# Graph attention: one column of 128 rows in every second chunk is picked from the table in SBUF by one-hot products and masks

## The diff under test

In the three attention passes, one chunk of every two (94 chunks of a layer, 282 in all) issues 15 indirect DMAs instead of 16. Its last column of 128 rows is made on the chip: the whole table is loaded once a layer into SBUF, 98 rows on each partition; a source index is split into a partition and a place. A comparison of `miota` with the partition gives a one-hot matrix, which TensorE transposes and ScalarE copies back; seven float32 products of it with 448 columns of the table bring, for each edge, all 98 rows of its partition to PSUM; seven multiplications by a one-hot mask over the 98 places and one reduction over them on VectorE leave the wanted row in `g`. A pick is spread over two chunks: six products and four multiplications in the first, the rest in the second. The loops that call these, and the counts of the semaphores, are cut here.

```diff
+        where_all = sb("where_all", [P, NC, 2])
+        where = [sb(f"where{b}", [P, 2]) for b in range(2)]
...
+        tab_sb = view(nodebuf, 0, [[F, NT], [1, F]])
+        picked = view(nodebuf, NT * F, [[F, NT], [1, F]])
+        one_p = view(nodebuf, 2 * NT * F, [[1, P]])
+        one_e = view(nodebuf, 2 * NT * F + P, [[1, P]])
+        one_t = view(nodebuf, 2 * NT * F + 2 * P, [[1, NT]])
...
+        p_part = bank[4:6]
+        p_one = bank[4][:, 0:P]
...
+                if step < 3:
+                    eng.dma_start(tab_sb, table.rearrange("(p t) c -> p t c", t=NT)).then_inc(C["tab"], 16)
...
             def gather_pass(pass_):
-                with eng.Fori(1 if pass_ == 0 else 0, NI - 1) as i:
+                few = W - 1 if pass_ < 3 else W
+                for i in range(1 if pass_ == 0 else 0, 2):
                     for k in range(NB):
-                        gather_edges(pass_, i * NB + (pass_ * NC + k), k)
+                        gather_edges(pass_, i * NB + (pass_ * NC + k), k, few if i == 1 and k == 3 else W)
+                with eng.Fori(2, NI - 1) as i:
+                    for k in range(NB):
+                        gather_edges(pass_, i * NB + (pass_ * NC + k), k, few if k % 2 else W)
                 for k in range(NB):
-                    gather_edges(pass_, NC - NB + (pass_ * NC + k), k, cols(NI - 1, k) // SQ)
+                    gather_edges(pass_, NC - NB + (pass_ * NC + k), k, few if k == 1 else cols(NI - 1, k) // SQ)
...
+                def turned(i, j):
+
+                    if type(i) is int and i == 1 and j == 0:
+                        eng.wait_ge(C["tab"], 16 * (layer + 1))
+                    need(eng, C["one"], i * 4 + (layer * (PICKS + 1) + j - 2) * 2 + 2)
+                    need(eng, C["mul"], i * (2 * PARTS) + (layer * PICKS + j - 2) * PARTS)
+                    eng.transpose(p_one, one_p, ident[:, :]).then_inc(C["turn"], 1)
+
+                def parts(i, j, h):
+
+                    c = layer * PICKS + j - 2
+                    if h == 0:
+                        need(eng, C["one_e"], i * 2 + (c + 1))
+                    for t in range(0, 6) if h == 0 else range(6, PARTS):
+                        need(eng, C["mul"], i * (2 * PARTS) + (c * PARTS + t - 1))
+                        eng.matmul(p_part[t % 2][:, 0:PT * F], one_e, view(nodebuf, t * PT * F, [[1, PT * F]]), start=True, stop=True)\
+                           .then_inc(C["part"], 1)
+
-                def front(i, k):
+                def front(i, k, pick=False):
...
                     restart_row(b, c).then_inc(E["pr"], 1)
+                    if pick:
+                        parts(i if k > 1 else i - 1, 0 if k > 1 else 1, k % 2)
                     need(eng, E["adf"], n)
...
+                def pick_rows(i, j):
+
+                    c = layer * (PICKS + 1) + j - 2
+                    v = i * NB + (NB + 1 if j else 3)
+                    need(eng, C["one"], i * 4 + c * 2)
+                    tick(eng, "ticks")
+                    src = where_all[:, v, :] if isinstance(v, int) else where_all[:, bass.ds(v, 1), :].rearrange("p c k -> p (c k)")
+                    copy(where[j][:, :], src).then_inc(C["where"], 1)
+
+                def pick_turned(i, j):
+                    need(eng, C["turn"], i * 2 + (layer * PICKS + j - 1))
+                    copy(one_e, p_one).then_inc(C["one_e"], 1)
...
                 with eng.Fori(1, NI - 1) as i:
                     for k in range(NB):
+                        if k % 2 == 0:
+                            pick_turned(i, k // 2)
+                            pick_rows(i + k // 2, 1 - k // 2)
                         chunk(i, k)
...
+                def ones(i, j):
+
+                    need(eng, C["where"], i * 2 + (layer * (PICKS + 1) + j - 1))
+                    v_.tensor_scalar(one_t, miota[:, 0:NT], where[j][:, 1:2], None, ALU.is_equal).then_inc(C["one"], 1)
+                    v_.tensor_scalar(one_p, miota[:, :], where[j][:, 0:1], None, ALU.is_equal).then_inc(C["one"], 1)
+
+                def keep(i, j, h):
+
+                    c = layer * PICKS + j - 2
+                    for t in range(0, 4) if h == 0 else range(4, PARTS):
+                        need(eng, C["part"], i * (2 * PARTS) + (c * PARTS + t + 1))
+                        v_.tensor_tensor(picked[:, t * PT:(t + 1) * PT, :], view(p_part[t % 2], 0, [[F, PT], [1, F]]),
+                                         view(nodebuf, 2 * NT * F + 2 * P + t * PT, [[1, PT], [0, F]]), ALU.mult).then_inc(C["mul"], 1)
+                    if h:
+                        need(eng, C["mul"], i * (2 * PARTS) + (c + 1) * PARTS)
+                        v_.tensor_reduce(g[1 if j else 3][:, W // 2 - 1, F:2 * F], view(nodebuf, NT * F, [[1, F], [F, NT]]), AX.X, ALU.add).then_inc(C["row"], 1)
...
-                def chunk(i, k):
+                def chunk(i, k, pick=False):
                     logits(i, k)
+                    if pick:
+                        keep(i, k // 2, k % 2)
                     lead(i if k + 1 < NB else i + 1, (k + 1) % NB)
                     sums(i, k)
+                    if pick and k % 2:
+                        ones(i + k // 2, 1 - k // 2)
+                        need(eng, C["row"], i * 2 + (layer * PICKS + k // 2 - 1))
```

More of the change, by code:

```diff
@@ L54 @@
 HALF = NC // 2
+PICKS = 2 * (NI - 2)
+PARTS = 7
+PT = NT // PARTS
 ROUND = float(3 * 2 ** 22)
@@ L243, in build @@
         e_g = [[sem(f"e_g{k}{h}") for h in range(2)] for k in range(NB)]
+        C = {n: sem("c_" + n) for n in ("tab", "all", "where", "one", "turn", "one_e", "part", "mul", "row")}
         M = {n: sem("m_" + n) for n in (
@@ L614, in gathered @@
             last = min(W // 2, max(0, cols(NI - 1, k) // SQ - h * (W // 2))) * 16
+            if h and k % 2:
+                skipped = NI - 2
+                if pass_ == 3:
+                    before = 3 * ((NI - 1) * (W // 2 * 16) + last - skipped * 16)
+                    return before + (NI - 1) * (W // 2 * 16) + last if type(i) is int and i == NI - 1 else i * (W // 2 * 16) + before + W // 2 * 16
+                before = pass_ * ((NI - 1) * (W // 2 * 16) + last - skipped * 16)
+                if type(i) is int and i == NI - 1:
+                    return before + (NI - 1) * (W // 2 * 16) + last - skipped * 16
+                if type(i) is int and i == 0:
+                    return before + W // 2 * 16
+                return i * ((W // 2 - 1) * 16) + (before + W // 2 * 16 + (16 if k == 1 else 0))
             before = pass_ * ((NI - 1) * (W // 2 * 16) + last)
@@ L708, in _ @@
                     source(0, k - 1)
-                with eng.Fori(1, NI - 1) as i:
+                for k in range(NB):
+                    front(1, k, k > 1)
+                    source(1 - (k == 0), (k - 1) % NB)
+                    if k % 2:
+                        turned(1, k // 2)
+                with eng.Fori(2, NI - 1) as i:
                     for k in range(NB):
-                        front(i, k)
+                        front(i, k, True)
                         source(i - (k == 0), (k - 1) % NB)
-                front(NI - 1, 0)
+                        if k % 2:
+                            turned(i, k // 2)
+                front(NI - 1, 0, True)
                 source(NI - 2, NB - 1)
+                parts(NI - 2, 1, 1)
                 for k in range(1, NB):
@@ L909, in _ @@
                     chunk(0, k)
+                    if k == 1:
+                        if layer == 0:
+                            eng.wait_ge(C["all"], 1)
+                        pick_rows(1, 0)
                 with eng.Fori(1, NI - 1) as i:
                     for k in range(NB):
+                        if k % 2 == 0:
+                            pick_turned(i, k // 2)
+                            pick_rows(i + k // 2, 1 - k // 2)
                         chunk(i, k)
@@ L1244, in _ @@
             per_node()
+            eng.wait_ge(S["src"], 32)
+            row_p, row_t = (view(where_all, h, [[2, NC]]) for h in range(2))
+            lk(v_.tensor_copy(row_t, view(idx_all, W - 1, [[W, NC]])))
+            lk(v_.tensor_scalar(row_p, row_t, 1.0 / NT, 0.5 / NT - 0.5, ALU.mult, ALU.add))
+            lk(v_.tensor_scalar(row_p, row_p, ROUND, None, ALU.add))
+            lk(v_.tensor_scalar(row_p, row_p, -ROUND, None, ALU.add))
+            v_.scalar_tensor_tensor(row_t, row_p, -float(NT), row_t, ALU.mult, ALU.add).then_inc(C["all"], 1)
             for layer in range(3):
@@ L1313, in _ @@
                     chunk(0, k)
+                ones(1, 0)
                 with eng.Fori(1, NI - 1) as i:
                     for k in range(NB):
-                        chunk(i, k)
+                        chunk(i, k, True)
                 for k in range(NB - 1):
```

## What the kernel has to compute

```python
def _gat(x, edge_index, W, att_s, att_d, bias, heads, ch, neg_slope):
    n = x.shape[0]
    h = (x @ W.T).reshape(n, heads, ch)
    a_s = (h * att_s[None]).sum(-1)
    a_d = (h * att_d[None]).sum(-1)
    src, dst = (edge_index[0], edge_index[1])
    logits = jax.nn.leaky_relu(a_s[src] + a_d[dst], neg_slope)
    m = jax.ops.segment_max(logits, dst, num_segments=n)
    m = jnp.where(jnp.isfinite(m), m, 0.0)
    ex = jnp.exp(logits - m[dst])
    denom = jax.ops.segment_sum(ex, dst, num_segments=n)
    alpha = ex / (denom[dst] + 1e-16)
    out = jax.ops.segment_sum(alpha[:, :, None] * h[src], dst, num_segments=n)
    return out.reshape(n, heads * ch) + bias
```

## Where the time went without the edit

| what | value |
|---|---|
| median of 3 runs | 16712.08 us (16710.5 to 16712.87) |
| profiled execution, its time | 16712.33 us |
| its span | 16709.9 us |
| GpSimd busy | 12581.0 us (75%), 13328 instructions |
| VectorE busy | 9734.4 us (58%) |
| TensorE busy | 5229.5 us (31%) |
| ScalarE busy | 2188.2 us (13%) |
| gathers from the attention table | 9375, busy 8845.7 us, idle before them 2859.7 us |

### Profiler output for the unedited kernel

One profiled execution on the slowest core, in us unless ns is written; L12 is line 12 of the kernel. 1 busy time (PEld: TensorE's weight loads), 2 busy tenths in 40 slices (PEclk: granted clock), 3 DMA queues, 4 the chain that ended last, 5 costly groups with the idle time before them and its releaser, 6 DMA issues. The chain is left out here.

```text
span 16709.9 us, 72365 instructions
## 1 busy us (share of the span) xinstructions
PE 5229.5 (31%) x6238; PEld 1538.5 (9%) x6238; DVE 9734.4 (58%) x11755; ACT 2188.2 (13%) x4747; POOL 12581.0 (75%) x13328
## 2 busy tenths in 40 slices
PE   2333333332233333333223333333322333333332
PEld 1000000000000000000000000000000111111110
DVE  6666666666466666666546666666664444444445
ACT  2111111111011111111101111111111111111110
POOL 7777777777777777777777777777777777777777
PEclk9999999999999999999999999999995666666665
DMA  2111111111011111111101111111112222222222
GB/s 77 58 55 55 56 55 57 55 58 48 20 29 29 29 29 29 29 29 29 28 20 29 29 29 29 28 29 29 29 34 71 79 79 79 79 79 79 79 79 56
DMA packets 639803, 794.38 MB, mean 48 GB/s; under 512 B 252774, under 2 KB 418460, under 8 KB 627084
## 3 DMA queue, kind: packets, MB, share of 16 engines
q0 software_dynamic: 426768, 272.89, 8.8%
q1 hardware_dynamic: 99804, 295.38, 4.8%
q10 hardware_dynamic: 113184, 225.69, 3.7%
HBM read 442.63 MB, written 350.37 MB: 47 GB/s over the span
## 5 line engine op out<-in xcount | busy, mean ns | idle before, releaser
L589 POOL DMA_INDIRECT g<-table,idx x9375 | 8845.7, 944 | 2859.7 <-issue 2856.5
L692 PE MATMUL bank<-ad,ad_sel 4*128 4x512 f32 (+1 forms) x2352 | 2211.8, 1088 | 5306.6 <-DVE adf L1265 5306.6
L589 POOL DMA_INDIRECT g<-tablex,idx x3125 | 2948.4, 943 | 952.4 <-issue 952.4
L1255 DVE STREAM_TRANSPOSE h_sb<-g 128x512 f32<-128x512 f32 (+1 forms) x588 | 606.9, 1032 | 4000.9 <-DMA g<-table,idx 4000.9
L735 PE MATMUL bank<-d_b,w_out 128*128 128x512 f32 (+1 forms) x784 | 728.9, 1085 | 2463.4 <-ACT d_b L936 2463.4
L676 PE MATMUL bank<-r_in,qsel 4*128 4x512 bf16 (+2 forms) x784 | 443.5, 566 | 2877.9 <-issue 1841.1
L1352 DVE STREAM_TRANSPOSE bank<-g 128x512 f32<-128x512 f32 x196 | 142.1, 725 | 1939.9 <-DMA g<-tablex,idx 1939.9
L701 PE MATMUL bank<-h_sb,w_as 128*128 128x512 f32 x1176 | 1216.9, 1139 | 137.7 <-DVE h_sb L1255 137.7
L692 PEld LDWEIGHTS bank<-ad,ad_sel 4*128 4x128 f32 x2352 | 677.6, 317 | 6218.8 <-DVE adf L1265 5602.6
L754 ACT ACTIVATE idx<-idx_all 128x16 int32 (+1 forms) x784 | 168.7, 216 | 6146.6 <-DVE h_sb L1255 3871.3
L1265 DVE TENSOR_TENSOR_SCAN adf<-r_sb,adf,bank 128x512 f32<-128x512 f32 (+1 forms) x588 | 710.6, 1209 | 114.4 <-PE bank L692 114.4
(11 more groups left out here) (225 smaller groups left out, 7127.0 us busy)
## 6 DMA issues: line engine op xcount, KB each, us to landing
state<-o_sb ACTq DMA_DIRECT2D x582, 288.0 KB, 2.1
g<-table,idx POOLq DMA_INDIRECT x9375, 2.3
auxx<-wide SPq DMA_DIRECT2D x97, 1056.0 KB, 4.2
xd_in<-auxx SPq DMA_DIRECT2D x194, 512.0 KB
xe_t<-in_edge_attr SPq DMA_DIRECT2D x196, 256.0 KB
g<-tablex,idx POOLq DMA_INDIRECT x3125, 2.4
vmax<-o_sb ACTq DMA_DIRECT2D x194, 256.0 KB, 2.1
r_in<-rrow SPq DMA_DIRECT2D x776, 4.0 KB
```

Of the source, the lines that this page charges most:

```text
L589: eng.indirect_dma_start(o, None, t[:, :], bass.IndirectOffsetOnAxis(ap=idx[k][:, j:j + 1], axis=0)).then_inc(e_g[k][j // (W // 2)], 16)
L692: last = eng.matmul(p_ad[:, 0:c], ad_sel[:, h, :], view(ad[b], h, [[2, c]], parts=NQ), start=(h == 0), stop=(h == 1))
L1255: v_.transpose(view(h_sb[b], 0, [[1, w], [w, SQ]]), view(g[k], 0, [[F, w], [1, F]])).then_inc(E["tin"], 1)
```

## Timing with the edit

The kernel now needs 2.0% more time.

| | median of 8 runs | lowest to highest |
|---|---|---|
| before | 16711.65 us | 16708.97 to 16715.05 |
| after | 17049.55 us | 17045.63 to 17051.05 |

The ratio is 1.0202, 95% interval [1.0191, 1.0213]: slower by 338 us; the interval lies clear of 1. The span of the profiled execution is 17048.1 us.

The account below looks back on a forecast made before the run. VectorE with TensorE was to become the pace: 26.5 + 8.3 + 5.5 = 40.3 us a pair against 39.9 before, 0.4 to 0.5 us on 282 pairs, about +125 us, hence 16840 us, range 16560 to 17180.

Parts of the forecast that it names:

- GpSimd's gathers set the pace before, at 1.248 us each: Attention passes before the change: GpSimd issues each gather in 943 ns busy plus 305 idle, 39.9 us a pair of chunks.
- One gather less in a pair puts GpSimd at 38.7 us, and VectorE with TensorE above it: Attention passes after: GpSimd needs 38.7 us a pair, VectorE with its waits for products 40.3, so VectorE with TensorE binds.
- The reduction at 3.4 us: VectorE's new reduction of 3136 elements, once a pair: 3.4 us, carried from reductions of 224 and 448 elements, stride assumed free.
- Seven multiplications at 0.624 us, comparisons of at most 0.285: VectorE's other new work in a pair: seven multiplications of 448 elements, 4.4 us, and two comparisons, 0.5 us.
- Waits for products, 5.5 us a pair: VectorE waiting for TensorE's products: 4.2 us in the first chunk (1.3, then three of 0.95), 1.3 in the second.
- The forecast pair: VectorE's whole turn for two chunks: 34.8 us of its own sequence plus 5.5 of waits, 40.3, against the old 39.9.
- the word "faster": The outcome that the changed kernel takes less time than the one before, given a chance of 0.29.

Follow-up runs that it names:

- run 723: Not a run label: 723 counts the attention gathers over 1 us in the changed kernel with multiplications reading the table, not the products; 16666.53 us, ratio 0.9955.

## Looking back

### Why the prediction had the way right and the size wrong

**The main cause.** The change is slower, 17049.55 against 16711.65 us (1.0202), because VectorE becomes the pace: a pair of chunks, paced before by GpSimd's 32 gathers at 39.94 us, now takes VectorE 40.97. The forecast was 16840 us, 128 us above the kernel before, so the way was right and the loss 2.6 times what was forecast. The largest single piece of it is the reduction: it reads its 98 values for each output 128 bytes apart and takes 5.38 us. With the same reduction reading neighbouring values it took 3.42 us and the kernel 16544.9 us, 0.9883 of the kernel before. By the two ratios the stride alone is worth some 530 us here (282 times 1.96 is 553) and decides between a gain and a loss.

**GpSimd's gathers set the pace before, at 1.248 us each: right.** The kernel before, with the 282 gathers taken out and no picks, took 0.9791 of its time, 349 us less where 352 was worked out.

**One gather less in a pair puts GpSimd at 38.7 us, and VectorE with TensorE above it: right.** With the picks in and all gathers kept the kernel took 1.0188 of the kernel before, the change 1.0202. The gathers taken away are worth 349 us where GpSimd is the pace and nothing that the intervals show where it is not. In the change GpSimd waited 140.8 us of 2000 for its next indices, and VectorE for no gather.

**The reduction at 3.4 us: this is the step that failed.** The prediction carried the time of two small reductions, of neighbouring values, over to one with a stride, and called the stride free as an assumption. Length scaled as it said (3.42 us when near), the stride added 1.96 us. The rows of the small reductions could not show it; the access pattern in the diff, `[[1, F], [F, NT]]`, did ask the question. The Trainium skill, "SBUF — State Buffer", Door 1: The DMA port swizzle, notes 16-byte lines in SBUF, with a penalty for each access that goes on to a new line, so that four float32 values are as far as a stride is free. The trace agrees in direction: 5.38 us at 128 bytes, 3.42 us side by side.

**Seven multiplications at 0.624 us, comparisons of at most 0.285: right.** 0.622 us, and 0.226 and 0.276 us.

**Waits for products, 5.5 us a pair: too large.** The waits were 213.6 us in 49 pairs, 4.36 us. The first wait was 1.29 (forecast 1.3) and the one behind the fifth multiplication 1.42 (forecast 1.3), but the later three were 0.87, 0.80 and none, where 0.95 each was forecast. The products themselves speed up on the way: in the chunk with six of them the granted clock goes from 0.50 to 1.00, and two products start 1.49 us apart early in it and 0.86 us apart late. Sized by lengths at half the clock throughout, they were too long. These windows of the kernel after hold the same four matmuls for the destination terms, first in the chunk with one product, then in that with six (window, its length, PE, PEld, DVE, ACT and POOL busy, then the granted clock, DMA share and GB/s):

```profile
6011.00:6015.00 4.00, 3.72 (x5) 1.17 (x5) 3.93 (x5) 0.12 (x1) 2.83 (x3) 0.50 0.05 8
...
6030.40:6032.60 2.20, 2.12 (x5) 0.79 (x6) 2.13 (x4) 0.00 (x0) 1.59 (x3) 1.00 0.09 15
```

```profile
6011.28 3.78 PE L743 MATMUL bank<-ad,ad_sel 4*128 4x512 f32 x4 [8.14 <-DVE adf L1368]
...
6030.48 2.06 PE L743 MATMUL bank<-ad,ad_sel 4*128 4x512 f32 x4 [1.00 <-DVE adf L1368]
```

3.78 us belong to 0.50 (1.2 GHz), 2.06 us to 1.00 (2.4 GHz).

**The two misses partly hid each other.** The forecast pair was 40.3 us: the reduction makes it 1.96 longer, the waits 1.1 shorter, and 41.1 is close to the 40.97 measured. With the waits at their true size and the reduction as forecast the sum would have been 39.2 us, and the word "faster". The run with near reads shows that this would have been right of such a kernel: VectorE took 39.1 us a pair there. So the direction of the prediction rested on a wait that was oversized; it held because of a reduction that was undersized, and that is luck.

**Left out of the sum: about 48 us.** 282 pairs at 1.03 us are 290 us of the 338. In the first layer before, GpSimd had gathered three to four chunks ahead while the set-up ran, and that layer was 70 us shorter than the later ones. With VectorE as the pace the lead is worth less (30 us), which costs 39 us; the layer also begins 8 us later. The split is read from the two traces and was not tried by itself.

**Why the kernel with near reads does not reach the one with the gathers out and no picks.** It took 152 us more. VectorE was still its pace, at 39.1 us a pair against the 38.8 that GpSimd needed in the other, and it waited for no gather in 2000 us. The three layers are 72, 33 and 36 us longer by the traces, the first most, as there the lead counts for less again. GpSimd issued nearly without a stop only because a lead that grows by a few tenths of a us a pair does not soon fill the four buffers; it then waited 57 us at the end of the second layer for the last stores, where it waited 17 in the kernel before.

**What stays open.** With the multiplications reading the table instead of the products the kernel took 0.9955 of the kernel before, so the waits for products lie on the path too; how much of the 338 us they are by themselves that run does not tell, as the new inputs slowed GpSimd at the same time. A kernel with a reduction of neighbouring values and multiplications that write without a stride was not found here: turning the order in the multiplications gave 3.42 us for the reduction, but 0.992 instead of 0.622 us for each multiplication, and 1.0074 of the time before.

### What to carry to other kernels

When work moves from the engine that sets the pace to one that waits, add up the receiver's whole turn, with the waits that the new work brings; what is taken off the first is worth only as much as the second leaves. Price a reduction or a multiplication by a row with the same access pattern, not only the same element count: at 128 bytes apart a read cost 1.6 times, and a write 98 floats apart 1.6 times, what neighbouring ones did. Where two estimates decide between faster and slower by less than either may be off, say so in the chances.

### What the runs showed of the hardware

- **Strides on VectorE.** A float32 reduction of 3136 elements took 3.42 us reading side by side and 5.38 us reading 128 bytes apart. A multiplication of 448 elements took 0.622 us writing side by side and 0.992 us writing 392 bytes apart.
- **VectorE slows GpSimd's gathers when both its inputs lie in SBUF.** Beside multiplications of the table in SBUF an indirect gather took 1.3 to 1.4 us instead of 0.95: of the 9093 attention gathers of that run 723 took over 1 us, and 721 of these ran beside such a multiplication. With one input in PSUM, as in the change, the gathers beside a multiplication stayed at 0.944 on average, none over 0.961. The Trainium skill, "SBUF — State Buffer", Who interferes with whom, says that a VectorE instruction with two SBUF inputs contends with a GpSimd instruction that reads SBUF. The trace agrees: 977 against 944 ns on average over 2000 us.
- **A granted clock that the instruction lengths do not bear out.** Over the stretch from 6000 to 8000 us the record of the kernel before shows 1.00, that of the kernel with only the gathers out 0.50, but the same matmuls took 1092 ns in the one and 1091 ns in the other. In the kernel after, a level of 1.00 goes with 2.06 us for four of them and 0.50 with 3.78. By length, then, the kernel before ran these at the lower level, 1.2 GHz: its record is not to be read as full speed there, and the fall of the page's clock row from 9 to 5 is no cause of the slower time. Two more executions of the kernel before had a mean clock of 0.528 and 0.899 on record and took 16741.8 and 16741.75 us. The groups and the windows, first before, then with the gathers out:

```profile
L692 PE MATMUL bank<-ad,ad_sel 4*128 4x512 f32 x400 | 377.7, 1092 | 933.2 <-DVE adf L1265 933.2
```

```profile
L707 PE MATMUL bank<-ad,ad_sel 4*128 4x512 f32 x408 | 385.0, 1091 | 882.3 <-DVE adf L1280 882.3
```

```profile
6000.00:8000.00 2000.00, 636.46 (x701) 175.03 (x700) 1260.20 (x1401) 277.12 (x602) 1511.78 (x1603) 1.00 0.12 29
```

```profile
6000.00:8000.00 2000.00, 653.34 (x722) 180.02 (x721) 1302.57 (x1450) 285.92 (x621) 1512.48 (x1600) 0.50 0.14 30
```
